# First step reordered around image 0, last image's band copies on two queues, z behind the turns

**Profiler page.** The page is one execution under the profiler, slowest core; times in us unless marked ns, Lnnn a source line. Parts: engine busy times, 40 slices in busy tenths (PEclk is TensorE's granted clock), DMA queues, the critical chain, the costliest instruction groups (busy, mean ns, idle before and its releaser), DMA issues.

```text
span 458.8 us, 8424 instructions
## 1 busy us (share of the span) xinstructions
PE 433.1 (94%) x3380; PEld 184.4 (40%) x3380; DVE 288.4 (63%) x708; ACT 209.9 (46%) x418; POOL 25.2 (5%) x37
## 2 busy tenths in 40 slices
PE   5798989899999999999999999999999999699996
PEld 2243334362446225622562345334443435135431
DVE  6788782738775795679576958686849245601321
ACT  1052671637563555375358544654555463422100
POOL 1000000100010001000000001000100000000000
PEclk9997998899999999999999999999999999989999
DMA  8900880388329952896269815981248322814244
GB/s 221 247 1 1 186 182 2 92 173 193 83 82 225 203 124 83 170 221 160 63 150 216 194 46 137 222 199 48 81 92 196 83 80 54 197 30 125 54 113 110
DMA packets 54183, 58.96 MB, mean 129 GB/s; under 512 B 6416, under 2 KB 43712, under 8 KB 53120
## 3 DMA queue, kind: packets, MB, share of 16 engines
q1 hardware_dynamic: 53856, 58.30, 54.3%
q10 hardware_dynamic: 288, 0.13, 0.1%
HBM read 17.95 MB, written 16.78 MB: 76 GB/s over the span
## 4 chain that ended last, share of the span: by engine, by line
PE 79%; DVE 6%; DMA 5%; ACT 4%; SPq 3%; issue 1%; POOL 0%; ACTq 0%; DVEq 0%; POOLq 0%
PE conv_ps L459 35%; PE wide L525 13%; PE wide L578 7%; PE mats L545 7%; PE wide L511 3%; DMA band<-band 2%; PE mats L551 2%; PE mats L562 2%; PE wide L535 2%; PE conv_ps L637 2%; ACT band L1024 1%; DMA qk<-qk 1%; ACT raw L1092 1%; DMA xin<-x 1%; PE mats L481 1%
## 5 line engine op out<-in xcount | busy, mean ns | idle before, releaser
L459 PE MATMUL conv_ps<-band,conv_w 128*64 128x512 f32 x768 | 182.5, 603 | 0.1
L753 DVE SCALAR_TENSOR_TENSOR x<-conv_ps,x 128x512 f32<-128x512 f32 x64 | 44.0, 687 | 62.8 <-PE conv_ps L459 62.1
L459 PEld LDWEIGHTS conv_ps<-band,conv_w 128*64 128x64 f32 x768 | 47.9, 135 | 86.7 <-issue 77.6
L1092 ACT ACTIVATE raw<-raw,neg_max 128x512 f32<-128x512 f32 x64 | 45.5, 711 | 54.9 <-DVE neg_max L927 50.0
L1024 ACT ACTIVATE band<-x,neg_mr,rstd 64x2048 f32<-64x2048 f32 x30 | 62.9, 2097 | 16.0 <-issue 8.8
L525 PE MATMUL wide<-band,weight_sb 128*64 128x462 f32 (+1 forms) x192 | 59.6, 778 | 6.4 <-DMA band<-band 6.4
L1108 ACT ACTIVATE x<-wide,mean_x 128x512 f32<-128x512 f32 x64 | 39.0, 688 | 31.6 <-PE wide L578 31.5
L861 DVE TENSOR_SCALAR_CACHE_REDUCE raw<-wide 128x512 f32<-128x512 f32 x64 | 40.4, 687 | 8.0 <-PE wide L511 7.8
L893 DVE BATCH_NORM_STATS2 bn<-x 128x6 f32<-128x512 f32 x64 | 39.7, 681 | 3.7 <-ACT x L1108 3.2
L780 DVE BATCH_NORM_STATS2 bn<-xin 128x6 f32<-128x512 f32 x64 | 39.2, 675 | 2.6 <-DMA xin<-x 2.6
L912 DVE STREAM_TRANSPOSE raw<-raw 128x1024 f32<-128x1024 f32 x32 | 39.5, 1234 | 0.1
(11 more groups left out here) (98 smaller groups left out, 338.2 us busy)
## 6 DMA issues: line engine op xcount, KB each, us to landing
out<-x SPq DMA_DIRECT2D x124, 128.0 KB, 2.4
xin<-x SPq DMA_DIRECT2D x28, 512.0 KB, 8.6
band<-band SPq DMA_DIRECT2D x32, 260.0 KB, 3.7
band<-band SPq DMA_DIRECT2D x30, 243.8 KB, 3.6
kT<-kT SPq DMA_DIRECT2D x16, 196.0 KB
kT<-kT_ends SPq DMA_DIRECT2D x16, 196.0 KB
xin<-x SPq DMA_DIRECT2D x8, 192.0 KB, 4.4
weight_sb<-weights SPq DMA_DIRECT2D x1, 816.5 KB, 7.9
```

Of the source, the lines that this page charges most:

```text
L459: mm = nc.tensor.matmul(conv_ps[64 * h:64 * h + 64, c % CONV_BANKS, :], conv_w[slot][:, h, kw, :], band[slot][h][:, PPC * c:PPC * (c + 1), ...
L753: V.scalar_tensor_tensor(y, conv_ps[:, c % CONV_BANKS, :].rearrange("p (g w) -> p g w", w=W), 0.0, y, ALU.max, ALU.add).then_inc(y_out, 1)
L1092: A.activation(logits[:, n, i], logits[:, n, i], ACT.Exp, bias=neg_max[:, i:i + 1], accum_out=part[:, i, n:n + 1]).then_inc(exp_done, 1)
```

**Starting point.**

| | before |
|---|---|
| median of 3 runs | 459.37 us (458.05 to 460.53) |
| profiled execution, its own time | 460.61 us |
| its span, mean granted clock | 458.8 us, 0.981 |
| PE busy | 433.1 us (94%) |
| DVE busy | 288.4 us (63%) |
| ACT busy | 209.9 us (46%) |
| POOL busy | 25.2 us (5%) |

**Computes.**

```python
def l0(x):                                  # attention over channels, x: (8, 32, 128, 128), ic = 16
    phi = softmax(conv1x1(x, w_phi).reshape(b, -1), axis=1).reshape(b, c, n)
    g = softmax(conv1x1(x, w_g).reshape(b, -1), axis=1).reshape(b, c, n)
    theta = conv1x1(x, w_theta).reshape(b, c, n)
    att = einsum('bcn,bdn->bcd', g, phi)
    y = einsum('bcd,bdn->bcn', att, theta)
    return einsum('bihw,oi->bohw', y.reshape(b, ic, h, w), w_mask)

def l1(x):                                  # a convolution whose 3x3 kernel is made from the image
    q, k = split(conv(x, w_qk, stride=3, 'VALID'), 2, axis=1)
    q, k = l2_normalised(q), l2_normalised(k)          # over a whole sample
    attn = correlation of k with q padded by 2, at 5 x 5 shifts      # (b, d, c, 5, 5)
    ak = conv(attn, weight, 'VALID')                   # 3x3
    kern = weight + l2_normalised(ak) * temperature
    return relu(conv(x, kern per image, padding 1))

def gn(v):                                  # one group per channel: mean and variance of each channel
    return (v - mean) / sqrt(var + 1e-5)

x = x + l0(gn(x))
x = x + l1(gn(x))
```

**Modification.** Step 0 (no image before it, `kern` false): VectorE takes five chunks of image 1's statistics before the sums and no more; the other three, the moments and the normalisation come at the end of its step, behind two band pieces of image 0 that VectorE now makes itself; ScalarE makes the other two. All halo copies of image 0 are issued at the end of step 0. TensorE's mean of image 1 moves behind three more fillers. Steps 0 and 1: the filler ahead of the maximum is 3 instead of 4, step 1 has no filler of 7 ahead of the strided convolution and 1 instead of 2 ahead of the correlation. All steps: a one-row halo copy moves from (0, 1) to (1, 1), the first logit transpose moves ahead of the fifth chunk of logits, two convolution units stand ahead of y1 and none between the last turn and z. Last image: store 3 of image 5 moves behind the band copies, and one band copy is issued from ScalarE's queue.

```diff
                     (0, 0): ((b0[64:96, 1:m + 1], b0[32:64, 0:m]), (b0[96:128, 0:m - 1], b0[0:32, 1:m])),
-                    (0, 1): ((b1[0:32, 1:m + 1], b1[96:128, 0:m]), (b1[32:64, 0:m - 1], b1[64:96, 1:m]),
-                             (b0[96:128, g:PAIRS], b1[64:96, 0:1])),
+                    (0, 1): ((b1[0:32, 1:m + 1], b1[96:128, 0:m]), (b1[32:64, 0:m - 1], b1[64:96, 1:m])),
                     (1, 0): ((b0[64:96, m + 1:PAIRS], b0[32:64, m:g]), (b0[96:128, m - 1:g], b0[0:32, m:PAIRS]),
                              (b1[0:32, 0:1], b0[32:64, g:PAIRS])),
-                    (1, 1): ((b1[0:32, m + 1:PAIRS], b1[96:128, m:g]), (b1[32:64, m - 1:g], b1[64:96, m:PAIRS])),
+                    (1, 1): ((b1[0:32, m + 1:PAIRS], b1[96:128, m:g]), (b1[32:64, m - 1:g], b1[64:96, m:PAIRS]),
+                             (b0[96:128, g:PAIRS], b1[64:96, 0:1])),
                 }
...
                 if kern and first:
-                    halos(k, 1 - slot, ((1, 0), (1, 1)))
+                    if k:
+                        halos(k, 1 - slot, ((1, 0), (1, 1)))
                 elif kern:
...
                     sp.dma_start(b1[32:64, BAND_CUT - 1:PAIRS - 1], b1[64:96, BAND_CUT:PAIRS]).then_inc(band_halo, 16)
-                    sp.wait_ge(band_own[0], per(k, 2, 2))
-                    sp.dma_start(b0[96:128, BAND_CUT - 1:PAIRS - 1], b0[0:32, BAND_CUT:PAIRS]).then_inc(band_halo, 16)
+                    sp.dma_start(b0[96:128, PAIRS - 1:PAIRS], b1[64:96, 0:1]).then_inc(band_halo, 16)
+                    store(c - 1, 3)
                 if conv:
...
                     store(c, 2)
-                if first:
+                if not kern and first:
+                    halos(t, slot, ((0, 1), (0, 0), (1, 1), (1, 0)))
+                elif first:
                     halos(t, slot, ((0, 0),))
-                if conv:
+                if conv and (ahead or not first):
                     store(c, 3)
-                if first:
+                if kern and first:
                     halos(t, slot, ((0, 1),))
...
                 fill(4)
-                idle(4)
+                idle(3)
                 if first:
...
                 fill(5)
-                idle(7)
+                if not kern:
+                    idle(7)
                 if kern:
...
                     idle(1)
-                fill(1)
+                fill(2)
                 if first:
...
                                      ).then_inc(y1_done, 1)
-                if ahead:
+                if ahead and kern:
                     column_mean(0, x_own, t + 1, x_mean)
...
                     turn(k, (2,), (-2, -1, QB, QB + 1))
-                fill(1)
                 if first:
...
                 if kern:
-                    idle(2)
+                    idle(1)
                 if kern:
...
                     column_mean(1, y_own, t, y_mean)
+                if ahead and not kern:
+                    idle(3)
+                    column_mean(0, x_own, t + 1, x_mean)
                 fill(1)
...
                     return
-                finish(0)
-                for n in range(4, CHUNKS):
-                    take_logits(n)
...
                 if first:
+                    dve.wait_ge(logit_out, per(t, CHUNKS, 2))
+                turn_logits(0)
+                finish(0)
+                for n in range(4, CHUNKS):
+                    take_logits(n)
+                if first:
                     dve.wait_ge(logit_out, per(t, CHUNKS, CHUNKS))
...
                                     ).then_inc(max_across, 1)
-                turn_logits(0)
                 if first:
...
                     dve.wait_ge(x_loaded[1 - slot], slot_loads(t + 1, 1 - slot))
-                    x_stats_bn(1 - slot, range(0, 3))
+                    x_stats_bn(1 - slot, range(0, 3 if kern else 5))
                 if first:
...
                     V.tensor_reduce(part2[:], part[:], AX.X, ALU.add).then_inc(part_done, 1)
-                if ahead:
+                if ahead and kern:
                     x_link = x_stats_own(t + 1, x_stats_bn(1 - slot, range(3, CHUNKS)))
...
                     V.tensor_copy(y1_sb[:], ps_y1).then_inc(y1_out, 1)
-                if ahead:
+                if ahead and kern:
                     moments(0, t + 1, x_link, x_mean, mean_x[1 - slot], x_vareps)
...
                     V.tensor_scalar(sq2[:], const("qk_of"), sq[:], None, ALU.mult).then_inc(qk_sq2, 1)
-                if ahead:
+                if ahead and kern:
                     x_stats_end(t + 1, 1 - slot, x_link, range(0, 1))
...
                     V.tensor_scalar(nrm[:], ps_nrm, EPS_L2 * EPS_L2, None, ALU.max).then_inc(nrm_max, 1)
-                if ahead:
+                if ahead and kern:
                     x_stats_norm(1 - slot, range(1, 3))
...
                                     ).then_inc(qk_scaled, 1)
-                if ahead:
+                if ahead and kern:
                     x_stats_norm(1 - slot, range(3, XPIECES))
...
                                            ).then_inc(y_neg, 1)
+                if not kern and first:
+                    normalise_band(t, slot, 0)
+                    normalise_band(t, slot, 1)
+                    x_link = x_stats_own(t + 1, x_stats_bn(1 - slot, range(5, CHUNKS)))
+                    moments(0, t + 1, x_link, x_mean, mean_x[1 - slot], x_vareps)
+                    x_stats_end(t + 1, 1 - slot, x_link, range(XPIECES))
                 if kern:
...
                 if kern:
-                    normalise_band(k, 1 - slot, ((1, 0), (1, 1)) if first else ((1, 0),))
+                    normalise_band(k, 1 - slot, (((1, 0), (1, 1)) if k else ()) if first else ((1, 0),))
                 if kern and not first:
+                    act.wait_ge(band_own[0], per(k, 2, 2))
+                    act.dma_start(band[1 - slot][0][96:128, BAND_CUT - 1:PAIRS - 1],
+                                  band[1 - slot][0][0:32, BAND_CUT:PAIRS]).then_inc(band_halo, 16)
                     for dst, rows in ((band[1 - slot][0][64:96, BAND_CUT + 1:PAIRS, 1:1 + W],
...
                 if first:
-                    normalise_band(t, slot, ((0, 0),))
+                    normalise_band(t, slot, ((0, 0),) if kern else ((0, 0), (1, 0)))
                 if kern:
                     spread_kernel(k, 1 - slot)
-                if ahead:
+                if kern and ahead:
                     normalise_band(t, slot, ((0, 1),))
...
             def step(t, slot, conv=True, kern=True, first=True, ahead=True):
-                if ahead:
+                if ahead and kern:
                     inverse_root(rstd[0][:], vareps[0][:], x_vareps, t + 1, x_rstd)
...
                     inverse_root(rstd[1][:], vareps[1][:], y_vareps, t, y_rstd)
+                if ahead and not kern:
+                    inverse_root(rstd[0][:], vareps[0][:], x_vareps, t + 1, x_rstd)
                 if kern:
...
```

**Outcome.** New time over old: 0.9877, so faster.

The changed kernel took 452.97 us (median of 4 runs, 452.4 to 453.32) against 458.71 us before (4 runs, 456.3 to 460.53): 5.7 us less, a ratio of 0.9877 with a 95% interval of 0.9827 to 0.9926. The range on record began at 453.6, so the time lies 0.6 us under it, and the gain is 1.7 times the 3.3 us of the forecast.

A forecast was written before the change was run, and what follows sets the result against it. TensorE was taken to bound most of the kernel; 0.6 us at the start, 2.2 at the end and 0.5 in the middle summed to 3.3 us, giving 456.1 us, range 453.6 to 458.8.

The forecast's parts named there:

- Last image: At the kernel's end, band copies ahead of the store, one on ScalarE's queue: band complete near 399.2, 2.2 us back.
- Second queue: In the last image, one band copy on ScalarE's queue helps the last issue end near 395.3; within the 2.2 us.
- Middle steps: In the middle steps, changed order (z after the last turn, first logit transpose earlier) returns little, about 0.5 us.
- Start: In step 0, image 1's statistics leave the path and fewer fillers run: worth about 0.6 us.
- The way to the other side: At the start, slow clock and late logits of image 1 lose 4 us: 460.7 us; chance of slower 0.06.

**Why the prediction had the direction right and the size too small.**

The main cause of the 5.7 us is the last image. The kernel before issued a store of four transfers ahead of the last band copies on SyncE's queue, and TensorE stood 4.3 us for those copies. With that part of the change alone the kernel took 454.9 us against 458.4, 3.5 us less; with only the store moved behind the copies, and no second queue, it took 453.8 against 458.5, and the wait was 1.6 us.

- **Last image, forecast 2.2 us, measured 3.5 (interval 2.2 to 4.9).** The mechanism, a store in front of the copies, was right and the size off. The step counted only the earlier landing of the copies. The wait fell by 2.7 us, from 4.3 to 1.6: between VectorE's last write of the band and the copy that landed last a single issue of 0.51 us was left, where the forecast had about 1.4 us (from the end of that write, 393.86 us before, to its 395.3), and that copy took 4.20 us where it had 3.88. And it left out what a stand does to the work behind it: the strided convolution took 7.89 us behind the 4.3 us stand and 7.33 behind the 1.6 us one, 0.6 us more (granted clock 0.60 in the four microseconds around its start before, 1.00 after). The two make 3.3 us. The forecast had priced that same loss at the start of the kernel and not here.
- **Second queue, counted as a help.** It gave nothing that can be seen. With one queue the wait was 1.62 us, with two 1.56. The issue saved, 0.59 us, came back as a longer time of the copy that landed last, 4.20 us in both traces with two queues for 3.63. The Trainium skill, in "DMA: Bandwidth & Descriptors", section "Issuing engines are not separate DMA queues", says that transfers started by different engines run on the same 16 DMA engines, and that starting them from several saves only the time of the issue. The traces agree, and here hardly any of that time was left as a gain, 0.06 of 0.59 us.
- **Middle steps, forecast 0.5 us, measured 1.9 (interval 1.2 to 2.8) when made alone.** Here the mechanism was wrong. The step looked at the waits for the norms' operand, which did not move: 1.0 us over five steps before and after. What it did not price is that two convolution units on end cost 1.76 us where two apart cost 0.90 and 1.01, 0.15 us in each of six steps, and the wait for the q halo, rows of q that SyncE's queue copies ahead of the correlation. That wait is gone with the new middle steps; with the old ones it was 0.4, 0.5, 0.7 and 1.1 us in four traces and absent in two, both with the fillers of the start taken out, one with and one without the new order of step 0; why it is absent there is not shown. From the strided convolution of image 1 to the placement of image 6's kernel three traces with the new middle steps show 270.3 us, six with the old ones 271.2 to 272.5. So the traces account for 0.9 to 2.2 us.
- **Start, forecast 0.6 us, measured 1.0 (interval 0.0 to 1.6) when made alone.** The sum came near because two misses partly cancelled. The forecast gave the fillers 1.4 us (0.4 ahead of the maximum, 1.0 before the correlation), which leaves its terms for the new order at a loss of 0.8. The fillers taken out alone (one ahead of the maximum, seven ahead of the strided convolution, one before the correlation) made 456.3 against 458.4 us, 2.1 us less, and the new order on top of them 457.4: it cost 1.1 us. Taken out of the whole change, it left 451.7 where the whole change has 453.0. In the traces image 1's strided convolution begins at 112.88 and 112.92 us without the new order, and at 113.61 and 113.85 with it. The forecast held the order's cost to be the stand: image 1's logits come behind the band pieces, TensorE stands for them (4.2 and 3.2 us) and then runs them slowly (2.02 for 1.14 us). The stand came, but without the new order TensorE stands as long for the band, 8.0 and 7.7 us. What differs behind it is that image 1's exponentials and five statistics of image 2 are done during that stand without the new order, and beside and just behind the convolution with it, where TensorE then waits 0.5 and 0.7 us for the attention matrix. How the rest of the cost comes about is open. The mark against which the gain was held was off as well. The second statistics, forecast at 49.9, were ready at 48.3, and image 0's strided convolution, forecast at 68.5, began at 67.35, and still little was won, because the 68.88 us of the kernel before came from an execution in which TensorE was granted less of its clock (0.62 from 38 to 47 us). The same instructions began it at 67.15 and 68.16 us in two other traces.
- **The way to the other side** was that the stand before image 1's logits costs the start 4 us. The stand came, 7.5 us of it in two pieces, and the new order cost about 1 us net.

So two terms were too small, that of the last image by 1.3 us and that of the middle by 1.4 us (by 0.7 at the low end of its interval), and in the start the fillers gave 0.7 us more and the new order cost 0.3 us more than forecast. The three parts made alone add up to 6.4 us where the whole change gave 5.7; the wait for the q halo, absent both with the new middle steps and with the fillers taken out, may be counted twice in that, and the intervals alone would cover the difference. The traces of before and after, held against each other, would have named another cause: they show 3.0 us at the start, but two other traces with the same TensorE instructions up to there are 2.7 and 3.7 us ahead of that of the kernel before.

**What to carry to other kernels.**

When a transfer that TensorE waits for stands behind one that nobody waits for on the same queue, swap them before anything else, and count with the wait the slow work that follows it. Reordering a stage to bring one operand early pays only if what it pushes back is not the next thing the bounding engine needs: here the band came early and the logits late, and taking the fillers out did better alone (456.3 against 457.4 us). And one trace of before is one execution: have a second one of the same instructions before a gain of under 1% is placed in a stage.

**What the runs showed of the hardware that was not expected.**

The kernel before took between 456.07 and 460.23 us in 26 executions on one chip, with a mean granted clock of 0.996 in the fastest and 0.983 in the slowest (though one of 457.05 us had 0.983 as well). How such executions part is seen in three traces whose TensorE instructions up to step 6 are the same. The rows give a stretch, its length, the busy time of PE, its weight loads, DVE, ACT and POOL, then the granted clock, the DMA share and GB/s. First the kernel before:

```profile
68.00:76.00 8.00, 7.12 (x22) 2.35 (x24) 2.52 (x6) 0.67 (x3) 0.00 (x0) 0.79 0.00 0
80.00:90.00 10.00, 7.80 (x77) 2.86 (x78) 7.44 (x20) 7.14 (x15) 1.95 (x2) 0.83 0.31 92
38.00:47.00 9.00, 8.21 (x71) 2.50 (x72) 7.20 (x18) 3.96 (x7) 0.55 (x1) 0.62 0.01 2
```

Then the kernel with the last image's part alone:

```profile
68.00:76.00 8.00, 7.84 (x49) 2.88 (x51) 2.14 (x5) 1.14 (x6) 0.00 (x0) 1.00 0.01 2
80.00:90.00 10.00, 7.62 (x82) 3.34 (x81) 8.68 (x19) 6.66 (x14) 1.95 (x2) 1.00 0.50 134
38.00:47.00 9.00, 7.33 (x72) 2.32 (x73) 7.69 (x20) 4.31 (x8) 0.55 (x1) 0.81 0.01 2
```

And the one with only the store moved:

```profile
68.00:76.00 8.00, 8.00 (x82) 3.49 (x79) 1.93 (x5) 1.88 (x8) 0.00 (x0) 1.00 0.01 2
80.00:90.00 10.00, 8.51 (x88) 4.36 (x89) 8.85 (x18) 5.64 (x12) 1.40 (x1) 1.00 0.55 138
38.00:47.00 9.00, 7.07 (x75) 2.62 (x76) 7.82 (x21) 4.85 (x8) 0.55 (x1) 1.00 0.06 8
```

The same stretch from 38 to 47 us, behind the same stand of 1.31 us, was granted 0.62, 0.81 and 1.00 of the full clock, that is, part of the first two was spent at 1.2 GHz and all of the third at 2.4 GHz. By the strided convolution of image 1 the first is 3.7 us behind the third (116.84 against 113.11). A short stand thus puts the clock at risk and does not settle it. The Trainium skill, in "TensorE: Matmul & The Clock Gate", section "Part 1: The HAM clock gate", says that the number of matmuls that one kernel runs at the low clock differs from run to run; these traces show a spread of that kind in the middle of a kernel. What decides it in one execution stays open; the second and the third trace were taken on two different chips.
